# Sorting edges for a graph network: TensorE's part as a loop over two groups, another order on TensorE and VectorE

## The chip, the cores and the metric

The kernel runs on one core of one Trainium2 chip. The metric is the device time of the kernel in microseconds (us). TensorE (PE) multiplies matrices (its weight loads are listed as PEld), VectorE is DVE, ScalarE is ACT, GpSimd is POOL, SyncE is SP. Each has its own instruction stream; they meet at semaphores.

## What is computed

Two graph-network layers over 6250 nodes with 128 features and 200000 edges. The first is an attention layer, the second three rounds of message passing with edge attributes:

```python
h = relu(layernorm(x))
h = h @ W;  score = h[src] @ a_src + h[dst] @ a_dst          # per edge, segments by src
e = exp(-leaky_relu(score)) * edge_weight
x = x + elu(segment_sum(e * h[dst], src) / segment_sum(e, src))
h = relu(layernorm(x))
for i in range(3):                                            # segments by dst
    aggr = segment_sum(relu(h[src] + edge_attr), dst)
    h = bn(relu(bn((h + aggr) @ W1[i] + b1[i])) @ W2[i] + b2[i])   # relu between rounds
x = x + h
```

`dst` is sorted, `src` is not.

## The kernel before

Edges are cut into 53 groups (`GROUPS`) of 3840, 30 (`T`) to a partition. Nodes are cut into 49 blocks (`BLOCKS`) of 128. The kernel has four stages: preparation (layer norm, `h @ W`, loads), **sorting**, attention (49 blocks of source nodes, each over all 53 groups in 9 chunks), and three rounds of message passing.

The sorting gives each edge of a group a slot: the edges of one source block get slots in one column, ranked by how many edges of the same block come before. The steps of group g, with the engine, the line in the profile and the semaphore that each step raises:

- `point_blocks` (VectorE, L1377, `s_blk`): a one-hot of the edge's source block, 49 x 30 to a partition, into one of `KINDS` buffers `blk_hot`.
- `count_base` (TensorE, L1879, `s_base`): 30 matmuls of 49 columns count the edges of each block in the partitions before.
- `keep_base` (ScalarE, L994, `s_base_kept`) copies the counts from PSUM into `rank_parts`.
- `count_before` (VectorE, L1403 and L1406, `s_scan`) finds equal blocks earlier in the partition; it needs the ranks of group g-1 done (`s_ranked`). The multiply at L1428 (`s_scan`) masks the counts by the one-hot.
- `sum_ranks` (TensorE, L1887, `s_ranked`): 78 matmuls of 30 columns against the identity add up the parts.
- `keep_rank` (ScalarE, L999, `s_rank`) copies the ranks out.
- `point_slots`: a one-hot of the slot, 14 of 30 edges by VectorE (L1396, `s_dpos`), 16 by ScalarE (L1009, L1013, `s_pos`).
- `place_rows` (VectorE, L1411 to L1419, `s_ridx`): the row in memory to which the edge's attributes go.
- `spread_fields` (VectorE, L1385, `s_fld`): five fields of the edge times the block one-hot, 7350 values to a partition, into one of two buffers.
- `fill_slots` (TensorE, L1899 and L1900, `s_perm`): 60 matmuls of 128 columns put the fields into slots; it needs `spread_fields` and both parts of `point_slots`.
- `keep_rows` (ScalarE, L1021 and L1024, `s_meta`) copies and stores the result, `turn_slots` (TensorE, L1908 and L1909, two fp32 products, `s_rowt`) transposes it, `keep_slots` (ScalarE, L1035 and L1036, `s_rowc`) keeps it. L1035 is left out from group 36 (`BUCKETS`) on, as are the last two operations of `place_rows`.

The order of the work on each engine is written out by hand, as the functions below show. ScalarE's is `keep_rank(g)`, `keep_base(g+1)`, `point_slots(g)`, `keep_rows(g-1)`, `keep_slots(g-2)` and isn't changed. The programs of VectorE, ScalarE and TensorE for the sorting are written out for all 53 groups; those of attention and message passing are loops on each engine (`Fori`), with waits on values that come from registers.

Beside the sorting, GpSimd scatters edge attributes, 128 rows at a time (`scatter_half`, L892), into a table in memory, 15 to a load (`load_half`, SyncE, L665), 1020 in all; it does so during the sorting and all through attention. On SyncE's queue the load number `SORT_LOADS` = 13 stands behind waits for the whole sorting and behind `load_windows` (L674). Message passing starts when attention and the scatters have ended.

Of the kernel before, what the change touches and what calls it, by code (L numbers as in the profile page):

```python
# [16 lines left out]
P = 128  # L17
# [4 lines left out]
BLOCKS = -(-NODES // P)  # L22
# [30 lines left out]
T = 30  # L53
GE = P * T
FULL = EDGES // GE
GROUPS = FULL + 1
# [6 lines left out]
FIELDS = 5  # L63
SORTED = 3 * BLOCKS
ALL_FIELDS = FIELDS * BLOCKS
KINDS = 3
BEFORE = T - 1
HALF_T = T // 2

# [107 lines left out]
def build(nc, x, src, dst, edge_attr, edge_weight, W, a, W1, b1, g_mlp, be_mlp, W2, b2, g_out, be_out, out):  # L177
    ctx = ExitStack()
    with ctx:
# [1085 lines left out]
        def _(vec):  # L1265
# [107 lines left out]
            def point_blocks(g):  # L1373
                if g >= KINDS:
                    vec.wait_ge(s_fld, g - KINDS + 1)
                    vec.wait_ge(s_base, g - KINDS + 1)
                vec.tensor_tensor(blk_hot[g % KINDS][:, :, :], iota_b[:, :, :], hi_bf[:, g, :].unsqueeze(1).to_broadcast([P, BLOCKS, T]),  # L1377
                                  ALU.is_equal).then_inc(s_blk, 1)
# [10 lines left out]
            def point_slots(g):  # L1389

                if g >= 2:
                    vec.wait_ge(s_perm, g - 1)
                if g == 1:
                    vec.wait_ge(s_nodes, FIRST_ROWS)
                vec.wait_ge(s_rank, g + 1)
                vec.tensor_tensor(pos_hot[g % 2][:, 0:BY_VECTOR, :], iota_one[:, :].unsqueeze(1).to_broadcast([P, BY_VECTOR, P]),  # L1396
                                  rank[:, g, 0:BY_VECTOR].unsqueeze(2).to_broadcast([P, BY_VECTOR, P]), ALU.is_equal).then_inc(s_dpos, 1)
# [21 lines left out]
                vec.copy_predicated(to, left_over[:, g, :].bitcast(I32), trash_row[:, :]).then_inc(s_ridx, 1)  # L1419

            point_blocks(0)
            for g in range(GROUPS):

                count_before(g)
                if g + 1 < GROUPS:
                    point_blocks(g + 1)
                vec.wait_ge(s_base_kept, W_STEPS + g + 1)
                vec.tensor_tensor(rank_parts[:, 0:BLOCKS, :], rank_parts[:, 0:BLOCKS, :], blk_hot[g % KINDS][:, :, :], ALU.mult).then_inc(s_scan, 1)  # L1428
                if g >= 1:
                    point_slots(g - 1)  # L1430
                    place_rows(g - 1)
                    spread_fields(g - 1)
                if g == FAR_AT:

                    vec.wait_ge(s_far, FAR_LOADED)
                    vec.tensor_reduce(far_flag[:, :], far_by_group[:, :, :], AX.X, ALU.max).then_inc(s_raw_used, 1)
            point_slots(GROUPS - 1)
            place_rows(GROUPS - 1)
            spread_fields(GROUPS - 1)


            vec.wait_ge(s_ridx, GROUPS)
# [401 lines left out]
        def _(pe):  # L1844
# [26 lines left out]
            pe.wait_ge(s_h_kept, FILLS)  # L1871


            def count_base(g):
                pe.wait_ge(s_blk, g + 1)
                if g >= 2:
                    pe.wait_ge(s_base_kept, W_STEPS + g - 1)
                for t in range(T):
                    ins = pe.matmul(ps[:, g % 2, 0:BLOCKS], tri[:, :], blk_hot[g % KINDS][:, :, t], start=(t == 0), stop=(t == T - 1))  # L1879
                ins.then_inc(s_base, 1)  # L1880

            def sum_ranks(g):
                pe.wait_ge(s_scan, 2 * g + 2)
                if g >= 2:
                    pe.wait_ge(s_rank, g - 1)
                for b in range(BLOCKS + BEFORE):
                    ins = pe.matmul(ps[:, 6 + g % 2, 0:T], ident_bf, rank_parts[:, b, :], start=(b == 0), stop=(b == BLOCKS + BEFORE - 1))  # L1887
                ins.then_inc(s_ranked, 1)

            def fill_slots(g):  # L1890
                pe.wait_ge(s_fld, g + 1)
                pe.wait_ge(s_pos, 2 * g + 2)
                pe.wait_ge(s_dpos, g + 1)
                if g >= 2:
                    pe.wait_ge(s_meta, 2 * g - 2)
                of = field[g % 2]
                for t in range(T):
                    hot = pos_hot[g % 2][:, t, :]
                    pe.matmul(ps[:, 2 + g % 2, 0:P], of[:, 0:P, t], hot, start=(t == 0), stop=False)  # L1899
                    ins = pe.matmul(ps[:, 2 + g % 2, P:2 * P], of[:, ALL_FIELDS - P:ALL_FIELDS, t], hot, start=False, stop=(t == T - 1))  # L1900
                ins.then_inc(s_perm, 1)

            def turn_slots(g):

                pe.wait_ge(s_meta, 2 * g + 2)
                if g >= 2:
                    pe.wait_ge(s_rowc, g - 1)
                pe.matmul(ps[:, 4 + g % 2, 0:SORTED], stage[:, 0, :], to_slot[:, :], start=True, stop=False)  # L1908
                pe.matmul(ps[:, 4 + g % 2, 2 * BLOCKS:SORTED], stage[:, 1, :], to_weight[:, :], start=False, stop=True).then_inc(s_rowt, 1)  # L1909

            pe.wait_ge(s_const, 7)
            count_base(0)
            for g in range(GROUPS):
                if g + 1 < GROUPS:
                    count_base(g + 1)
                sum_ranks(g)
                if g >= 1:
                    fill_slots(g - 1)
                if g >= 2:
                    turn_slots(g - 2)  # L1920
            fill_slots(GROUPS - 1)
            turn_slots(GROUPS - 2)
            turn_slots(GROUPS - 1)
# [222 lines left out]
```

## Time and profile before

| | |
|---|---|
| time, median of 3 runs | 4141.78 us (4141.09 to 4141.86) |
| the profiled execution | 4146.3 us |
| its span, first to last instruction | 4144.6 us |
| busy share of the span: PE, DVE, ACT, POOL | 94%, 86%, 74%, 70% |
| mean granted clock of TensorE | 0.957 of 2.4 GHz |

The profile is of one execution. Busy time is the time in which at least one instruction of the engine runs. A matmul's end is modelled, and matmuls overlap, so a busy TensorE need not be at its peak. The granted clock is a share of full speed and has two levels, 1.00 (2.4 GHz) and 0.50 (1.2 GHz).

### The profile page before, as it was taken

Reading aid. Unit: us, or ns where it says so; the run is one execution under the profiler, and the core shown is the slowest. Engines: PE = TensorE matmul, PEld = TensorE weight load, DVE = VectorE, ACT = ScalarE, POOL = GpSimd, SP = SyncE. Lnnn points to the kernel's source line nnn. Section 1 sums busy time; section 2 is a strip of 40 time slices with the busy share of each in tenths; the row PEclk is TensorE's granted clock in tenths of the full one; section 3 lists DMA queues with packets and bytes.
Section 4 is the critical chain, followed back from the end, with each engine's and each line's share of the span. In section 5 each row is a group of like instructions: output and inputs, shape, how many; then the busy total and the mean of one; then the engine's idle time right before and its main releaser. Section 6 shows DMA issues by size and latency. Waiting matters only on the chain.

```text
span 4144.6 us, 151501 instructions
## 1 busy us (share of the span) xinstructions
PE 3882.9 (94%) x50473; PEld 3752.4 (91%) x50475; DVE 3559.5 (86%) x6822; ACT 3083.5 (74%) x7853; POOL 2896.2 (70%) x2598
## 2 busy tenths in 40 slices
PE   3899996999999999979999999899999989999998
PEld 3899996999999999969999999689999968999996
DVE  7799984777777777778888888789999978999997
ACT  3799984677777777767777767678878867888886
POOL 2288884777777777766777777367777736777773
PEclk7788898999999999989999999999999999999999
DMA  9988889897999888969899999689999957999995
GB/s 142 236 267 269 270 270 341 227 248 247 254 244 251 257 249 247 249 200 305 311 319 316 306 324 319 191 279 319 318 308 315 316 182 268 315 312 317 312 322 186
DMA packets 710002, 1132.45 MB, mean 273 GB/s; under 512 B 157402, under 2 KB 535084, under 8 KB 709564
## 3 DMA queue, kind: packets, MB, share of 16 engines
q1 hardware_dynamic: 493068, 787.26, 56.6%
q10 hardware_dynamic: 133200, 176.14, 17.4%
q0 software_dynamic: 83552, 166.66, 12.7%
q8 instruction: 110, 1.80, 0.2%
q14 instruction: 72, 0.59, 0.0%
HBM read 883.83 MB, written 246.33 MB: 273 GB/s over the span
## 4 chain that ended last, share of the span: by engine, by line
PE 40%; POOL 33%; issue 11%; DMA 7%; SPq 5%; DVE 3%; ACT 1%; DVEq 0%; POOLq 0%; ACTq 0%; PEld 0%; PEldq 0%
POOL attr_by_slot L892 30%; PE ps L2028 17%; PE ps L2048 12%; PE ps L2072 6%; POOL unit_x L956 3%; DMA unit_x<-gin_rows,unit_src 3%; PE ps L2051 2%; PE ps L2119 2%; DMA src_row<-rows_by_group 1%; DMA attr_by_slot<-late_attr,late_ridx 1%; PE ps L2062 1%; DMA abuf<-in_edge_attr 1%; SPq L645 1%; SPq L674 1%; SPq L669 1%
## 5 line engine op out<-in xcount | busy, mean ns | idle before, releaser
L956 POOL DMA_INDIRECT unit_x<-gin_rows,unit_src x1449 | 1465.2, 1011 | 497.9 <-issue 343.8
L892 POOL DMA_INDIRECT attr_by_slot<-abuf,ridx x1020 | 1290.0, 1265 | 459.6 <-issue 309.3
L2028 PE MATMUL ps<-x_parts,src_turned 128*128 128x128 bf16 x15876 | 1138.1, 221 | 25.1 <-ACT ps L1173 23.1
L2028 PEld LDWEIGHTS ps<-x_parts,src_turned 128*128 128x128 fp8e4 x15876 | 949.8, 99 | 71.2 <-issue 28.1
L1173 ACT ACTIVATE ps<-sums 128x512 f32<-128x512 f32 x1512 | 825.5, 546 | 198.8 <-DMA sums<-attr_by_slot 74.3
L1080 ACT ACTIVATE val<-ps,val 128x128 f32<-128x128 f32 x2597 | 720.0, 376 | 180.7 <-DVE val L1527 180.7
L1683 DVE TENSOR_TENSOR dst_hot<-ps,dl_slot 128x896 fp32r<-128x896 f32 x756 | 816.0, 1079 | 0.1
L1951 PE MATMUL ps<-val,src_hot 128*128 128x129 f32 x5194 | 693.5, 283 | 1.7 <-DVE sums L1467 1.2
L2048 PE MATMUL ps<-all_split_msg,dst_hot 128*128 128x256 f32 x3528 | 651.7, 305 | 16.2 <-DVE all_split_msg L1690 16.2
L1181 ACT ACTIVATE all_split_msg<-ps 128x512 fp32r<-128x512 f32 x1008 | 544.0, 540 | 147.7 <-PE ps L2028 125.5
L1690 DVE SCALAR_TENSOR_TENSOR all_split_msg<-ps,all_split_msg 128x512 fp32r<-128x512 f32 x1008 | 607.8, 615 | 18.5 <-ACT all_split_msg L1181 13.4
L1951 PEld LDWEIGHTS ps<-val,src_hot 128*128 128x128 f32 x5194 | 619.3, 192 | 2.2 <-DVE sums L1467 1.3
L1938 PE MATMUL ps<-h_win,turned_hot 128*128 128x130 bf16 x7791 | 585.5, 221 | 36.0 <-ACTq L1083 17.8
L1938 PEld LDWEIGHTS ps<-h_win,turned_hot 128*128 128x128 bf16 x7791 | 503.7, 97 | 42.6 <-issue 26.9
L2048 PEld LDWEIGHTS ps<-all_split_msg,dst_hot 128*128 128x128 f32 x3528 | 481.4, 191 | 20.1 <-issue 12.5
L1940 PE MATMUL ps<-s_parts,turned_hot 128*128 (+1 forms) x2597 | 433.2, 167 | 0.0
L1519 DVE TENSOR_TENSOR src_hot<-iota_one,low 128x768 f32<-128x768 f32 (+1 forms) x441 | 416.1, 944 | 0.0
L2072 PE MATMUL ps<-unit_hot,unit_attr 128*128 128x64 f32 x2898 | 345.6, 271 | 0.0
L2072 PEld LDWEIGHTS ps<-unit_hot,unit_attr 128*128 128x128 f32 x2898 | 341.0, 192 | 0.0
L1515 DVE TENSOR_REDUCE z<-ps 128x6 f32<-128x24 f32 (+1 forms) x490 | 83.5, 179 | 265.7 <-PE ps L1940 264.9
L1453 DVE TENSOR_SCALAR turned_hot<-turned_hot,lane_one 128x1536 bf16<-128x1536 bf16 (+1 forms) x441 | 267.7, 607 | 19.2 <-DMA turned_hot<-rows_by_block 19.2
L1713 DVE TENSOR_TENSOR unit_attr<-unit_attr,unit_x 128x896 f32<-128x896 f32 x207 | 225.4, 1089 | 65.9 <-DMA unit_x<-gin_rows,unit_src 65.8
(268 smaller groups left out, 5771.0 us busy)
## 6 DMA issues: line engine op xcount, KB each, us to landing
sums<-attr_by_slot SPq DMA_DIRECT2D x756, 448.0 KB
turned_hot<-rows_by_block ACTq DMA_DIRECT2D x392, 384.0 KB
attr_by_slot<-zeros SPq DMA_DIRECT2D x36, 3136.0 KB
unit_attr<-in_edge_attr SPq DMA_DIRECT2D x204, 448.0 KB
abuf<-in_edge_attr SPq DMA_DIRECT2D x68, 960.0 KB
src_turned<-src_hots SPq DMA_DIRECT2D x504, 112.0 KB
src_row<-rows_by_group SPq DMA_DIRECT2D x252, 112.0 KB
src_hots<-src_turned SPq DMA_DIRECT2D x252, 112.0 KB
```

What stands on the lines that cost most here:

```text
L892: pool.indirect_dma_start(out=attr_table, out_offset=bass.IndirectOffsetOnAxis(ap=ridx[:, g, t0 + t:t0 + t + 1], axis=0), in_=abuf[:, k % ...
L956: pool.indirect_dma_start(out=unit_x[:, half_place(k), t, :], out_offset=None, in_=gin_rows[n], in_offset=bass.IndirectOffsetOnAxis(ap=uni ...
L1080: ins = act.activation(val[:, slot, t, 0:D], given(slot, t)[:, 0:D], ACT.Copy, scale=val[:, slot, t, D:SUM])
L1173: act.activation(ps[:, BANK[h], 0:tiles * D].rearrange("p (b d) -> p b d", d=D), attr[:, first:first + tiles, :], ACT.Copy).then_inc(s_see ...
L1181: act.activation(to, ps[:, BANK[h], 0:tiles * D].rearrange("p (b d) -> p b d", d=D), ACT.Relu).then_inc(s_msg, 1)
L1683: vec.tensor_tensor(dst_hot[:, HOT[c], :, :], iota_ps.unsqueeze(1).to_broadcast([P, G_TILES, P]), dl.rearrange("p o b -> p (o b)").unsquee ...
L1690: vec.scalar_tensor_tensor(split_msgs[n][:, SPLIT_PLACES[n][c], 1, inner, :], ps[:, BANK[h], 0:tiles * D].rearrange("p (b d) -> p b d", d= ...
L1938: pe.matmul(to[:, 0:ROW], turned_hot[:, 0, at:at + P], window_of(g)[:, part * ROW:(part + 1) * ROW], start=(t % 3 == 0 and part == 0), sto ...
L1951: ins = pe.matmul(ps[:, 6, 0:SUM], src_hot[:, slot, t, :], val[:, slot, t, :], start=(c == 0 and t == 0), stop=(c == A_CHUNKS - 1 and t == ...
L2028: ins = pe.matmul(ps[:, BANK[h], k * D:(k + 1) * D], src_turned[:, b * P:(b + 1) * P], x_parts[:, part, b, :], start=False, stop=(k == til ...
L2048: ins = pe.matmul(ps[:, 7, 0:2 * D].rearrange("p (k d) -> p k d", d=D), dst_hot[:, HOT[c], b % G_TILES, :], split_msgs[n][:, SPLIT_PLACES[ ...
L2072: ins = pe.matmul(ps[:, 6, 0:U_WINDOW], unit_attr[:, half_place(k), t, :], unit_hot[:, half_place(k), t, :], start=(t == 0), stop=(t == ti ...
```

## The change

`KINDS` goes from 3 to 2: two buffers of block one-hots. On VectorE, `spread_fields(g)` comes right behind the multiply of group g, ahead of `point_slots(g)` and `place_rows(g)`, and all three come in turn g of the loop in place of turn g+1; `point_blocks` runs two groups ahead in place of one and stands behind `spread_fields(g)`. On TensorE, `count_base(g+2)` stands between `fill_slots(g-1)` and `turn_slots(g-2)`, and groups 4 to 49 are a loop of 23 turns over two groups each. Inside it the waits are on values computed from the loop's register; buffers and PSUM banks go by the static `k`.

```diff
--- before.py
+++ after.py
@@ -63,7 +63,8 165.46:595.25 429.79, 426.18 (x7744) 424.71 (x7741) 397.30 (x421) 405.13 (x1019) 372.25 (x162) 0.87 0.83 279
 FIELDS = 5
 SORTED = 3 * BLOCKS
 ALL_FIELDS = FIELDS * BLOCKS
-KINDS = 3
+KINDS = 2
+FIRST_LOOPED = 4
 BEFORE = T - 1
 HALF_T = T // 2
 
@@ -1419,24 +1420,21 165.46:595.25 429.79, 426.18 (x7744) 424.71 (x7741) 397.30 (x421) 405.13 (x1019) 372.25 (x162) 0.87 0.83 279
                 vec.copy_predicated(to, left_over[:, g, :].bitcast(I32), trash_row[:, :]).then_inc(s_ridx, 1)
 
             point_blocks(0)
+            point_blocks(1)
             for g in range(GROUPS):
 
                 count_before(g)
-                if g + 1 < GROUPS:
-                    point_blocks(g + 1)
                 vec.wait_ge(s_base_kept, W_STEPS + g + 1)
                 vec.tensor_tensor(rank_parts[:, 0:BLOCKS, :], rank_parts[:, 0:BLOCKS, :], blk_hot[g % KINDS][:, :, :], ALU.mult).then_inc(s_scan, 1)
-                if g >= 1:
-                    point_slots(g - 1)
-                    place_rows(g - 1)
-                    spread_fields(g - 1)
+                spread_fields(g)
+                if g + KINDS < GROUPS:
+                    point_blocks(g + KINDS)
+                point_slots(g)
+                place_rows(g)
                 if g == FAR_AT:
 
                     vec.wait_ge(s_far, FAR_LOADED)
                     vec.tensor_reduce(far_flag[:, :], far_by_group[:, :, :], AX.X, ALU.max).then_inc(s_raw_used, 1)
-            point_slots(GROUPS - 1)
-            place_rows(GROUPS - 1)
-            spread_fields(GROUPS - 1)
 
 
             vec.wait_ge(s_ridx, GROUPS)
@@ -1871,53 +1869,68 165.46:595.25 429.79, 426.18 (x7744) 424.71 (x7741) 397.30 (x421) 405.13 (x1019) 372.25 (x162) 0.87 0.83 279
             pe.wait_ge(s_h_kept, FILLS)
 
 
-            def count_base(g):
+            def count_base(g, k=None):
+                k, steady = (g, g >= 2) if k is None else (k, True)
                 pe.wait_ge(s_blk, g + 1)
-                if g >= 2:
+                if steady:
                     pe.wait_ge(s_base_kept, W_STEPS + g - 1)
                 for t in range(T):
-                    ins = pe.matmul(ps[:, g % 2, 0:BLOCKS], tri[:, :], blk_hot[g % KINDS][:, :, t], start=(t == 0), stop=(t == T - 1))
+                    ins = pe.matmul(ps[:, k % 2, 0:BLOCKS], tri[:, :], blk_hot[k % KINDS][:, :, t], start=(t == 0), stop=(t == T - 1))
                 ins.then_inc(s_base, 1)
 
-            def sum_ranks(g):
+            def sum_ranks(g, k=None):
+                k, steady = (g, g >= 2) if k is None else (k, True)
                 pe.wait_ge(s_scan, 2 * g + 2)
-                if g >= 2:
+                if steady:
                     pe.wait_ge(s_rank, g - 1)
                 for b in range(BLOCKS + BEFORE):
-                    ins = pe.matmul(ps[:, 6 + g % 2, 0:T], ident_bf, rank_parts[:, b, :], start=(b == 0), stop=(b == BLOCKS + BEFORE - 1))
+                    ins = pe.matmul(ps[:, 6 + k % 2, 0:T], ident_bf, rank_parts[:, b, :], start=(b == 0), stop=(b == BLOCKS + BEFORE - 1))
                 ins.then_inc(s_ranked, 1)
 
-            def fill_slots(g):
+            def fill_slots(g, k=None):
+                k, steady = (g, g >= 2) if k is None else (k, True)
                 pe.wait_ge(s_fld, g + 1)
                 pe.wait_ge(s_pos, 2 * g + 2)
                 pe.wait_ge(s_dpos, g + 1)
-                if g >= 2:
+                if steady:
                     pe.wait_ge(s_meta, 2 * g - 2)
-                of = field[g % 2]
+                of = field[k % 2]
                 for t in range(T):
-                    hot = pos_hot[g % 2][:, t, :]
-                    pe.matmul(ps[:, 2 + g % 2, 0:P], of[:, 0:P, t], hot, start=(t == 0), stop=False)
-                    ins = pe.matmul(ps[:, 2 + g % 2, P:2 * P], of[:, ALL_FIELDS - P:ALL_FIELDS, t], hot, start=False, stop=(t == T - 1))
+                    hot = pos_hot[k % 2][:, t, :]
+                    pe.matmul(ps[:, 2 + k % 2, 0:P], of[:, 0:P, t], hot, start=(t == 0), stop=False)
+                    ins = pe.matmul(ps[:, 2 + k % 2, P:2 * P], of[:, ALL_FIELDS - P:ALL_FIELDS, t], hot, start=False, stop=(t == T - 1))
                 ins.then_inc(s_perm, 1)
 
-            def turn_slots(g):
+            def turn_slots(g, k=None):
+                k, steady = (g, g >= 2) if k is None else (k, True)
 
                 pe.wait_ge(s_meta, 2 * g + 2)
-                if g >= 2:
+                if steady:
                     pe.wait_ge(s_rowc, g - 1)
-                pe.matmul(ps[:, 4 + g % 2, 0:SORTED], stage[:, 0, :], to_slot[:, :], start=True, stop=False)
-                pe.matmul(ps[:, 4 + g % 2, 2 * BLOCKS:SORTED], stage[:, 1, :], to_weight[:, :], start=False, stop=True).then_inc(s_rowt, 1)
+                pe.matmul(ps[:, 4 + k % 2, 0:SORTED], stage[:, 0, :], to_slot[:, :], start=True, stop=False)
+                pe.matmul(ps[:, 4 + k % 2, 2 * BLOCKS:SORTED], stage[:, 1, :], to_weight[:, :], start=False, stop=True).then_inc(s_rowt, 1)
 
             pe.wait_ge(s_const, 7)
+            def sort_group(g, k=None):
+                at = g if k is None else k
+                sum_ranks(g, k)
+                if k is not None or g >= 1:
+                    fill_slots(g - 1, None if k is None else at - 1)
+                if k is not None or g + 2 < GROUPS:
+                    count_base(g + 2, None if k is None else at + 2)
+                if k is not None or g >= 2:
+                    turn_slots(g - 2, None if k is None else at - 2)
+
+            LOOPS = (GROUPS - 2 - FIRST_LOOPED) // 2
             count_base(0)
-            for g in range(GROUPS):
-                if g + 1 < GROUPS:
-                    count_base(g + 1)
-                sum_ranks(g)
-                if g >= 1:
-                    fill_slots(g - 1)
-                if g >= 2:
-                    turn_slots(g - 2)
+            count_base(1)
+            for g in range(FIRST_LOOPED):
+                sort_group(g)
+            with pe.Fori(0, LOOPS) as i:
+                for k in range(FIRST_LOOPED, FIRST_LOOPED + 2):
+                    sort_group(2 * i + k, k)
+            for g in range(FIRST_LOOPED + 2 * LOOPS, GROUPS):
+                sort_group(g)
             fill_slots(GROUPS - 1)
             turn_slots(GROUPS - 2)
             turn_slots(GROUPS - 1)
```

## Rows read from the trace of the kernel before

**Rows 1.** Busy time by stretch: steady sorting, attention. Columns as in the first line.
```profile
core 0: us, PE busy (x) PEld busy (x) DVE busy (x) ACT busy (x) POOL busy (x), PEclk, DMA share, GB/s
...
165.46:595.25 429.79, 426.18 (x7744) 424.71 (x7741) 397.30 (x421) 405.13 (x1019) 372.25 (x162) 0.87 0.83 279
742.20:1808.60 1066.40, 1065.88 (x14571) 1060.44 (x14571) 830.72 (x2616) 770.53 (x2897) 828.37 (x782) 1.00 0.88 246
```

**Rows 2.** Waits, 165.46 to 595.25 us: us in total, times, longest.
```profile
DVE hi_before L1403 <- PE ps L1887: 28.8, 32, 5.0
ACT rank L999 <- PE ps L1887: 18.0, 26, 3.7
```

**Rows 3.** Timeline of VectorE, one group: start, us, engine, line, operation.
```profile
312.20 0.19 DVE L1403 SCALAR_TENSOR_TENSOR hi_before<-hi_bf 128x30 bf16<-128x30 bf16 x1 [0.83 <-PE ps L1887]
...
313.81 0.92 DVE L1428 TENSOR_TENSOR rank_parts<-rank_parts,blk_hot 128x1470 bf16<-128x1470 bf16 x1
314.65 2.02 DVE L1396 TENSOR_TENSOR pos_hot<-iota_one,rank 128x1792 bf16<-128x1792 f32 x1
...
317.35 3.98 DVE L1385 TENSOR_TENSOR field<-blk_hot,fld 128x7350 bf16<-128x7350 bf16 x1
321.25 0.18 DVE L1403 SCALAR_TENSOR_TENSOR hi_before<-hi_bf 128x30 bf16<-128x30 bf16 x1
```

**Rows 4.** Timeline of ScalarE, the same group.
```profile
312.20 0.20 ACT L999 ACTIVATE rank<-ps 128x30 f32<-128x30 f32 x1 [0.64 <-PE ps L1887]
...
321.30 0.25 ACT L999 ACTIVATE rank<-ps 128x30 f32<-128x30 f32 x1
```

**Rows 5.** Timeline of ScalarE, a late group.
```profile
588.74 0.20 ACT L999 ACTIVATE rank<-ps 128x30 f32<-128x30 f32 x1 [0.72 <-PE ps L1887]
...
597.74 0.26 ACT L999 ACTIVATE rank<-ps 128x30 f32<-128x30 f32 x1
```

**Rows 6.** Busy time of two groups, from rank pass to rank pass.
```profile
300.05:310.04 9.99, 9.99 (x175) 9.99 (x173) 9.16 (x11) 9.33 (x24) 8.77 (x5) 0.83 1.03 360
310.04:318.71 8.67, 8.67 (x176) 8.67 (x174) 7.71 (x11) 7.86 (x24) 7.45 (x5) 1.00 1.06 365
```

**Rows 7.** Busy time inside them: part of a rank pass, its fill, the next fill.
```profile
300.05:301.75 1.70, 1.70 (x70) 1.70 (x68) 1.50 (x1) 1.56 (x5) 1.70 (x1) 1.00 0.88 298
...
302.05:307.02 4.97, 4.97 (x67) 4.97 (x63) 4.71 (x7) 4.78 (x14) 4.05 (x4) 0.69 1.06 369
...
312.02:315.67 3.65, 3.65 (x66) 3.65 (x63) 3.43 (x5) 3.47 (x9) 2.95 (x3) 1.00 1.06 363
```

**Rows 8.** Timeline of TensorE, from the turn to the rank pass.
```profile
307.02 0.47 PE L1908 MATMUL ps<-to_slot,stage 128*128 128x147 f32 x2
...
307.48 2.74 PE L1879 MATMUL ps<-blk_hot,tri 128*128 128x49 bf16 x30
310.04 2.13 PE L1887 MATMUL ps<-rank_parts,sums 128*128 128x30 bf16 x78
```

**Rows 9.** Timeline after the sorting: GpSimd's wait for a load, SyncE's queue.
```profile
675.99 0.96 POOL L892 DMA_INDIRECT attr_by_slot<-abuf,ridx  x1 [26.36 <-DMA abuf<-in_edge_attr]
...
626.05 40.34 SPq L674 DMA_DIRECT2D h_win<-att_rows  x35
```

**Rows 10.** TensorE's sequencer by line (ns min/median/max); the instruction queue.
```profile
L1996 PEldq COMPARE_BRANCH  x45: 76/208/231, 767.2 to 1787.1; - x45
...
L2102 PEldq COMPARE_BRANCH  x99: 76/208/226, 1919.6 to 4077.6; - x99
...
L2020 PEldq ALU_OP  x1188: 32/32/36, 1900.2 to 4076.2; - x198
...
L1893 PEldq EVENT_SEMAPHORE  x53: 51/51/1623, 102.3 to 609.3; - x53
...
q8 instruction: 110, 1.80, 0.2%
```

**Rows 11.** Waits, 88 to 165.46 us.
```profile
PE ps L1887 <- issue: 6.7, 4, 3.0
```

## The prediction

> **What bounds the kernel now.** I read the stages first, as stretches of the span [rows 1]. From 742 to 1809 us (attention) TensorE is busy 1065.88 of 1066.40 us, and that stage is not edited. The edit lies in the sorting, 53 groups between 88 us and about 618 us. In its steady part, from the rank pass of group 6 at 165.46 us to that of group 51 at 595.25 us, it takes 429.79 / 45 = 9.55 us a group. All three engines look full there (TensorE 426.18, VectorE 397.30, ScalarE 405.13 of 429.79), so busy shares don't tell which one sets the pace.
>
> The list of waits does [rows 2]: in those 430 us VectorE waits 32 times for TensorE's rank pass (28.8 us) and ScalarE 26 times (18.0 us). TensorE waits for almost nobody. TensorE is the bound, by a few tenths of a us a group.
>
> How far could the others go? Between two of VectorE's first operations of a group with no wait between them lie 321.25 - 312.20 = 9.05 us [rows 3]; for ScalarE it is 321.30 - 312.20 = 9.10 us, and 597.74 - 588.74 = 9.00 us in the late groups, which keep no target rows [rows 4, 5]. So the floor is 9.1 us for about 32 of the 45 groups and 9.0 us for the last 13: 9.07 us in the mean.
>
> TensorE's own length varies by group: 9.99 us at a mean granted clock of 0.83 and 8.67 us at 1.00, with the same instructions [rows 6]. Inside the slow one [rows 7] the clock is 1.00 in the first 1.70 us of the rank pass, then 0.50 (the 1.2 GHz level), and the fill that follows takes 4.97 us at a mean of 0.69, against 3.65 us at 1.00. The mean clock of 0.87 over these 430 us [rows 1] says that (1 - 0.87) / 0.5 = 26% of the time, 2.5 us a group, is at the lower level. What TensorE did before the fall: turn_slots, 30 count matmuls of 49 columns (2.74 us), then the rank pass of 78 matmuls of 30 columns (2.13 us), that is about 4.7 us of narrow work without a break [rows 8].
>
> Does a shorter sorting shorten the kernel? GpSimd's scatters run on to the end of attention and are as much on the chain as TensorE, so they have to move too. They do: GpSimd waits 26.36 us for the next load of edge attributes (begins again at 675.99 us), and this load stands on SyncE's queue behind the 35 window loads that begin at 626.05 us, once the last group is sorted [rows 9]. So the load comes x us earlier when the sorting ends x us earlier. GpSimd's scatters before it come earlier only by about half of that, since it makes one per 2.7 us during sorting (162 in 430 us) and one per 1.4 us after (782 in 1066 us) [rows 1]; the other half comes out of the 26 us wait. So x goes through to the end one to one.
>
> **The change, part by part.**
>
> *Order on TensorE.* Before: ranks(g), fill(g-1), turn(g-2), count(g+2). After: ranks(g), fill(g-1), count(g+2), turn(g-2). Not one matmul more or less; turn_slots (two fp32 products, about 0.46 us) moves from ahead of the counts to between counts and ranks. The 4.7 us of narrow work become 2.6 us and 2.0 us with fp32 products between. The trace before has no such order, so I bound it: if the clock falls as now, nothing changes (9.55 us a group); if it never falls, a TensorE group is 8.67 us and the floors of the other engines decide. I take half-way in frequency: in half of the groups the pace is the floor, in the other half the clock still falls, but later in the group, and costs half of the present 1.3 us: 8.67 + 0.65 + 0.2 (for the register work below) = 9.5 us. Mean (9.07 + 9.5) / 2 = 9.28 us: gain 45 x (9.55 - 9.28) = 12.1 us. Ends: 0 us, and 45 x (9.55 - 9.07) = 21.6 us.
>
> *The loop.* 23 turns of two groups stand for groups 4 to 49; groups 0 to 3 and 50 to 52 stay written out. It adds one compare-and-branch per turn (208 ns median on TensorE's sequencer in the attention loop) and one register operation (32 ns) for most waits, ten waits a group; a wait's own instruction (51 ns) was there before [rows 10]. What hides it is the sequencer running ahead of the array: the attention loop has 45 such branches and register waits of its own and idles 0.52 us in 1066 [rows 1]. The one tight place is the step from ranks to fill, four waits behind matmuls that start every 27 ns (2.13 us / 78) [rows 8]: I count 0.2 us there. Against a floor of 9.1 us and 8.67 us of work it is covered; where TensorE sets the pace it is in the 9.5 above. Bounds: 0, and all in the open, 10 x (0.032 + 0.051) + 0.208 / 2 = 0.93 us a group.
>
> *Instructions fetched.* Early on TensorE stops in mid-pass for nothing that the trace shows, 4 times, 6.7 us [rows 11]; I read this as instructions that come late while the queues are full. All of it lies before 165 us, in groups that the new program also runs for the first time (0 to 3 written out, 4 and 5 the first turn of the loop). So no gain: 0, at most these 6.7 us. That a loop of this size stays on the engine is shown by the instruction queue: 110 packets in the whole run, fewer than one for each of the 45 + 99 branches in TensorE's present loops [rows 10].
>
> The Trainium skill speaks against a loop here ("Runtime: NRT & Kernel Launch", Instruction fetch mechanics): a taken branch to a target outside the window of two pages has to fetch it before it goes on. By that rule each of 22 jumps back would stall; the page also gives TensorE four times the instruction memory of the others. The packet count of this trace disagrees with a fetch per turn for the attention loop, whose body (14571 matmuls in 46 blocks, 317 a turn) is nearly as long as the new one (2 x 170).
>
> *VectorE's order and two buffers of block one-hots.* No operation added. spread_fields(g) (3.98 us) moves ahead of point_slots(g), so that it covers the 2.1 us of the rank pass that point_slots(g) waits for; both then come in group g instead of g+1. VectorE's sum stays 9.05 us [rows 3]. The new wait in the loop is point_slots(g) for rank(g); behind it on VectorE are place_rows(g), count_before(g+1) and the multiply that ranks(g+1) needs. By the starts in rows 3 point_slots and place_rows take 317.35 - 314.65 = 2.7 us, count_before about 0.8 (half of 313.81 - 312.20, the other half being the one-hots) and the multiply 0.84: 4.4 us after the ranks are there, and TensorE has fill, counts and turn to do meanwhile, 8.67 - 2.0 = 6.6 us: 2 us to spare, where it was about 4. The third buffer isn't missed: one-hots of g+2 are written after the spread of g, whose counts ended long before. The gates of the fill by spread_fields go (a few us of TensorE's waits, inside the sum above). spread(g) now needs fill(g-2) ended: about 5 us after ranks(g-1) at the low clock, just when VectorE gets there; its 0.5 us of slack covers that.
>
> *Start.* Ranks of group 1 are held back behind spread(0), 3.98 us, by some 3 us. But the first fill waits for that same spread in the old order too, so only the ranks (2.1 us) come between. Cost 0 to 2.1 us; I take 1.
>
> *End.* The last fill needs ScalarE's position one-hots of group 52 in either order, so spreading earlier gains about 0.
>
> Sum: -12.1 + 1 = -11.1 us on a profiled execution of 4146.3 us (span 4144.6), the same on the median of 4141.78 us of the runs, which lies 4.5 us lower: 4141.8 - 11.1 = about 4131 us.
>
> **Rivals.**
>
> 1. *The clock falls as before.* For it: 2.5 us a group at the low level is a lot, and the work is the same; against: the unbroken narrow stretch is halved. TensorE stays the bound; fill gates and register work nearly cancel: -3 to +8 us, about 4143 us.
> 2. *The register work opens a gap (slower).* Place: ranks to fill, four waits with a register operation each, 4 x 0.083 = 0.33 us, plus the branch. If the clock isn't helped every tenth counts: 46 x 0.33 = +15 us, 4157 us. With the clock at 1.00 throughout it would decide only above 9.55 - 8.67 = 0.9 us. Against it: the attention loop's missing idle; but its matmuls are wider.
> 3. *The jump back misses the instructions (slower).* 22 jumps at the 1.7 us (6.7 / 4) that an early stop takes are +37 us, 4179 us, less where the sequencer is ahead.
> 4. *Everything works.* The clock hardly falls and the floors are reached: -18 to -22 us, 4122 us.
> 5. *Startup stops go or move.* Up to 6.7 us either way; it adds to any of these.
>
> **How the numbers follow.** A measurement here can tell about 0.2%, 8.3 us, from no change. Chances: forecast (gain of 8 to 18 us) 0.41; rival 4, 0.12; rival 1, 0.29; rival 2, 0.13; rival 3, 0.05. Faster: 0.41 + 0.12 = 0.53. Same: rival 1 and a third of rival 2 (a gap below 0.2 us) = 0.33. Slower: the rest, 0.14. The range leaves out half of rival 4 and rival 3 and the worst of rival 2: 4120 to 4153 us; the forecast's own is 4124 to 4134 us.
>
> **What the profile after would show.** Groups of 9.1 to 9.5 us in place of 9.55 in the mean, the granted clock of the steady sorting at 0.93 or more in place of 0.87; VectorE's wait moved from count_before to point_slots; almost no wait of TensorE for spread_fields; window loads on SyncE's queue starting near 615 us instead of 626.05, and GpSimd's 26 us wait some 5 us shorter. Wrong if the clock stays at 0.87 (rival 1), if TensorE idles for issue between ranks and fill (rival 2) or after count and turn at every second group (rival 3). Attention's 1066.4 / 46 = 23.2 us a block must not move.

## The result and the profile after

| | before | after |
|---|---|---|
| median of 8 runs each, one chip | 4140.59 us (4136.54 to 4141.86) | 4172.34 us (4167.23 to 4180.67) |
| ratio, 95% interval | | 1.0079 (1.0068 to 1.009) |
| span of the profiled execution | 4144.6 us | 4174.5 us |
| one group of the steady sorting | 9.55 us | 407.97 / 45 = 9.07 us |
| granted clock there | 0.87 | 0.95 |
| GpSimd's scatters in these 45 groups | 162 | 141 |
| window loads begin on SyncE's queue | 626.05 us | 658.47 us |

The change costs 0.8%. The part that it edits got faster, by as much as rival 4 said; what follows it starts later. "Windows" below are the 35 `load_windows` transfers into `h_win`, without which attention can't go on. The same two stretches after, by busy time (the second is attention less its slower beginning), answer to [rows 1]:

```profile
core 0: us, PE busy (x) PEld busy (x) DVE busy (x) ACT busy (x) POOL busy (x), PEclk, DMA share, GB/s
164.85:572.82 407.97, 403.52 (x7743) 400.89 (x7742) 399.31 (x422) 399.22 (x1021) 356.62 (x141) 0.95 0.75 252
775.00:1835.00 1060.00, 1056.71 (x14468) 1050.60 (x14466) 826.48 (x2601) 762.82 (x2871) 822.86 (x779) 1.00 0.87 246
```

The sorting gained 21.8 us, and attention is as full as it was. But GpSimd has the same busy share (0.87) for 21 scatters fewer, and the DMA engines move 252 GB/s in place of 279. The waits of the same stretch (us in total, times, longest) answer to [rows 2]: VectorE's 32 waits for the rank pass are gone; left are one other wait for TensorE and eight short ones of the position one-hots for ScalarE's ranks.

```profile
DVE sums L1386 <- PE ps L1901: 4.2, 1, 4.2
...
DVE pos_hot L1397 <- ACT rank L1000: 1.8, 8, 0.3
```

Where it was lost is seen between the sorting and attention. The last matmul of the last fill starts at 595.4 us, 22 us earlier than before (617.6 us). TensorE then waits 18.86 us for the start of attention (17.75 us before), does what windows loaded earlier allow, and stops (timeline of TensorE):

```profile
623.82 2.24 PE L1964 MATMUL ps<-val,src_hot 128*128 128x129 f32 x12
668.26 0.48 PE L1951 MATMUL ps<-h_win,turned_hot 128*128 128x130 bf16 x3 [42.20 <-issue]
```

Before, once attention had begun (637.14 us), its longest stop in these blocks was 7.19 us. What it lacks now are the windows, `h_win`. The timeline of SyncE's queue after:

```profile
593.06 0.33 SPq L666 DMA_DIRECT2D abuf<-in_edge_attr  x1
593.44 29.95 SPq L651 DMA_DIRECT2D attr_by_slot<-zeros  x3
623.43 13.14 SPq L666 DMA_DIRECT2D abuf<-in_edge_attr  x1
636.62 11.24 SPq L651 DMA_DIRECT2D attr_by_slot<-zeros  x2
658.47 32.68 SPq L675 DMA_DIRECT2D h_win<-att_rows  x35
```

The queue takes its issues in order: load 11 of edge attributes (`abuf`), the clears that follow each `load_half` (zeros written to the table of slots), load 12, its clears, some 10 us of value loads, and only then the windows. The same place of the kernel before, first in its queue, then in its chain of work that ended last (start, us, what):

```profile
566.66 0.33 SPq L665 DMA_DIRECT2D abuf<-in_edge_attr  x1
567.03 16.70 SPq L650 DMA_DIRECT2D attr_by_slot<-zeros  x3
```


```profile
601.41 3.63 DMA attr_by_slot<-abuf,ridx
605.06 0.33 SPq L665
605.44 0.53 SPq L650
606.02 6.73 SPq L650
612.79 1.00 SPq L669
...
624.62 0.84 SPq L669
626.05 2.25 SPq L674
```

So before, too, the windows were not waiting for the sorting, whose last step (`keep_slots` of group 52) began at 619.4 us while the queue was still busy with value loads. They waited for a scatter, the 165th (landed 605.04 us), on which load 12 waits since it reuses that buffer. After, the scatters have fallen behind: load 11, which waits in the same way for the 150th, enters the queue at 593.06 instead of 566.66 us, and its clears hold the queue for 29.95 us instead of 16.70, until 623.4 us. The 165th scatter starts at 609.9 instead of 601.4 us, and by then isn't what holds load 12. From load 12 to the windows lie 35.0 us instead of 21.0: load 12 takes 13.14 us to issue (0.33 before), its clears 11.24 (7.3 before). Together +18.4 and +14.0 = +32.4 us. Of these, 21.0 us arrive at attention's last matmul (1830.6 instead of 1809.6 us). The span is 29.9 us longer; the other 8.9 us lie in message passing, which isn't edited and whose length differs by up to 22 us among the ten traces of this document, so that the nearness of 32.4 and 29.9 is partly chance.

Why the scatters are late is seen with GpSimd's and VectorE's timelines of one group side by side:

```profile
300.19 4.43 POOL L893 DMA_INDIRECT attr_by_slot<-abuf,ridx  x1 [0.30 <-issue]
304.92 2.58 POOL L893 DMA_INDIRECT attr_by_slot<-abuf,ridx  x1 [0.30 <-issue]
307.81 1.23 POOL L893 DMA_INDIRECT attr_by_slot<-abuf,ridx  x1 [0.30 <-issue]
309.34 4.43 POOL L893 DMA_INDIRECT attr_by_slot<-abuf,ridx  x1 [0.30 <-issue]
```

```profile
299.79 3.98 DVE L1386 TENSOR_TENSOR field<-blk_hot,fld 128x7350 bf16<-128x7350 bf16 x1
303.81 0.93 DVE L1378 TENSOR_TENSOR blk_hot<-iota_b,hi_bf 128x1470 bf16<-128x1470 bf16 x1
304.65 2.02 DVE L1397 TENSOR_TENSOR pos_hot<-iota_one,rank 128x1792 bf16<-128x1792 f32 x1
```

A scatter takes 0.97 us when nothing hinders it. One begun at 300.19, while `spread_fields` runs (to 303.77), ends 0.85 us after it. The next starts at 304.92, but `point_slots` began at 304.65: it ends at 307.50, again 0.83 us after that operation. One fits in before the next `spread_fields`: three a group in 36 of the groups, four in 8. Before, `spread_fields` came last in the group, with the short operations of the next one and VectorE's wait between it and the next `point_slots`, and GpSimd made four in 29 groups and three in 15.

### The profile page after: what moved, and what is told of

Its sections match the earlier page's. It is cut to its first block, busy times and chain, and to the rows that moved or that the text cites. A ratio compares the mean times of both kernels' runs of the same rounds, so it can differ in the third digit from the quotient of the medians.

```text
span 4174.5 us, 151687 instructions
## 1 busy us (share of the span) xinstructions
PE 3865.4 (93%) x50473; PEld 3731.5 (89%) x50475; DVE 3560.3 (85%) x6822; ACT 3073.8 (74%) x7853; POOL 2894.8 (69%) x2598
## 4 chain that ended last, share of the span: by engine, by line
PE 42%; POOL 24%; issue 13%; DVE 8%; DMA 6%; ACT 4%; SPq 2%; DVEq 0%; ACTq 0%; POOLq 0%; PEld 0%; PEldq 0%
POOL attr_by_slot L893 20%; PE ps L2041 16%; PE ps L2061 12%; PE ps L2085 6%; POOL unit_x L957 4%; PE ps L2064 2%; ACT pos_hot L1010 2%; DMA unit_x<-gin_rows,unit_src 2%; DMA src_row<-rows_by_group 2%; PE ps L2132 2%; DMA attr_by_slot<-late_attr,late_ridx 2%; DVE pos_hot L1397 1%; DVE sums L1386 1%; DVE field L1386 1%; PE ps L1964 1%
## 5 line engine op out<-in xcount | busy, mean ns | idle before, releaser
L2061 PEld LDWEIGHTS ps<-all_split_msg,dst_hot 128*128 128x128 f32 x3528 | 480.9, 191 | 21.8 <-issue 9.5
```

Of the source, the lines that this page charges most:

```text
L2061: ins = pe.matmul(ps[:, 7, 0:2 * D].rearrange("p (k d) -> p k d", d=D), dst_hot[:, HOT[c], b % G_TILES, :], split_msgs[n][:, SPLIT_PLACES[ ...
```

## The experiments

All were timed in three rounds beside the kernel before; its median was 4142.08 us for the first four and 4140.44 us for the others (single runs 4127 to 4157 us). The expectations weigh four explanations. Queue theory: fewer scatters bring load 12, and with it the windows behind it on SyncE's queue, in late. Gap theory: how many scatters GpSimd makes depends on the width of VectorE's gaps between long operations. Fetch theory: TensorE's stop is instructions that come late behind the loop. Clock theory: the narrow matmuls without a break bring the low clock.

### TensorE's sorting written out

```diff
-            for g in range(FIRST_LOOPED):
-                sort_group(g)
-            with pe.Fori(0, LOOPS) as i:
-                for k in range(FIRST_LOOPED, FIRST_LOOPED + 2):
-                    sort_group(2 * i + k, k)
-            for g in range(FIRST_LOOPED + 2 * LOOPS, GROUPS):
+            for g in range(GROUPS):
                 sort_group(g)
```

> The changed kernel with TensorE's sorting program written out for all 53 groups, no loop; VectorE's order, the two buffers and TensorE's new order stay. Queue theory (GpSimd makes 3 scatters per group in place of 4 because point_slots now follows spread_fields almost at once; so load 12 of the edge attributes and the window loads behind it on SyncE's queue come late, and attention with them): nothing changes, 4172 us within 5, steady sorting still about 9.07 us a group, window loads again start near 658 us. Fetch theory (TensorE's stop of 42 us at 626 us is instructions that come late behind the loop): the stop goes, 4120 to 4131 us.

Measured: 4163.84 us, ratio 1.0059 (1.0043 to 1.0074), an interval that overlaps the changed kernel's (the median is 8.5 us lower, in another set of runs). The busy row, and the instruction queue of the page, which takes 50 packets in the changed kernel:

```profile
163.00:572.96 409.96, 401.82 (x7743) 399.15 (x7742) 400.01 (x422) 400.10 (x1022) 359.32 (x141) 0.96 0.76 253
```

```profile
q8 instruction: 110, 1.80, 0.2%
```

9.11 us a group, 141 scatters, windows at 658.05 us: the same kernel without the loop. The loop is not the loss, nor the gain of the sorting.

### The new order on TensorE alone

The kernel before, with only this:

```diff
             count_base(0)
+            count_base(1)
             for g in range(GROUPS):
-                if g + 1 < GROUPS:
-                    count_base(g + 1)
                 sum_ranks(g)
                 if g >= 1:
                     fill_slots(g - 1)
+                if g + 2 < GROUPS:
+                    count_base(g + 2)
                 if g >= 2:
                     turn_slots(g - 2)
```

> The kernel before with one edit: on TensorE count_base(g+2) stands between fill_slots(g-1) and turn_slots(g-2), written out. Clock theory of the prediction: a mean granted clock near 0.95 and about 9.1 us a group in the steady sorting, in place of 0.87 and 9.55; without it 9.55 us and 4141 us. Queue theory: VectorE's order is the old one, GpSimd keeps nearly 4 scatters per group, load 12 comes no later than in the kernel before, and the gain of the sorting (up to 20 us) comes through: 4120 to 4135 us. Fetch theory: the program is written out, so also 4120 to 4131 us.

Measured: 4154.78 us, ratio 1.003 (1.0015 to 1.0046), slower than before. Busy row, SyncE's queue, and one wait of TensorE:

```profile
163.55:581.74 418.19, 405.94 (x7743) 402.50 (x7742) 397.35 (x421) 402.88 (x1022) 363.55 (x151) 0.94 0.79 263
```

```profile
616.58 0.33 SPq L665 DMA_DIRECT2D abuf<-in_edge_attr  x1
616.95 17.21 SPq L650 DMA_DIRECT2D attr_by_slot<-zeros  x2
641.64 38.46 SPq L674 DMA_DIRECT2D h_win<-att_rows  x35
```

```profile
PE ps L1899 <- DVE field L1385: 4.9, 13, 0.6
```

The pace is 418.19 / 45 = 9.29 us and the clock 0.94, with VectorE's order untouched. The scatters fall from 162 to 151 all the same. What got shorter is time in which VectorE was idle: it waits 16 times for the rank pass (14.9 us) instead of 32 times (28.8 us), and the groups with a fourth scatter fall from 29 to 15. Windows come 15.6 us later, the span is 14.8 us longer. So a faster TensorE alone already costs time.

### place_rows between the two long operations

The changed kernel, with `place_rows` of the group before in the gap (called the winner below), and `place_rows(GROUPS - 1)` behind the loop:

```diff
                 spread_fields(g)
                 if g + KINDS < GROUPS:
                     point_blocks(g + KINDS)
+                if g >= 1:
+                    place_rows(g - 1)
                 point_slots(g)
-                place_rows(g)
```

> The changed kernel, loop and all, with place_rows(g-1) moved on VectorE between point_blocks(g+2) and point_slots(g), which opens 0.8 us more between spread_fields and point_slots. Queue theory: a free scatter fits into each of two gaps, 4 scatters per group in place of 3, load 12 and the window loads come 30 us or more earlier: 4115 to 4135 us. Fetch theory: 4172 us, nothing changes after the loop.

Measured: **4114.82 us, ratio 0.9927 (0.9901 to 0.9952)**, 57.5 us below the changed kernel and faster than the one before. Busy row, GpSimd, VectorE:

```profile
164.78:572.80 408.02, 402.81 (x7743) 399.93 (x7742) 399.95 (x424) 399.42 (x1021) 346.18 (x177) 0.95 0.92 312
```

```profile
301.02 3.59 POOL L893 DMA_INDIRECT attr_by_slot<-abuf,ridx  x1 [0.30 <-issue]
304.92 0.97 POOL L893 DMA_INDIRECT attr_by_slot<-abuf,ridx  x1 [0.30 <-issue]
306.19 2.08 POOL L893 DMA_INDIRECT attr_by_slot<-abuf,ridx  x1 [0.30 <-issue]
308.57 1.29 POOL L893 DMA_INDIRECT attr_by_slot<-abuf,ridx  x1 [0.30 <-issue]
```

```profile
303.80 0.92 DVE L1378 TENSOR_TENSOR blk_hot<-iota_b,hi_bf 128x1470 bf16<-128x1470 bf16 x1
...
305.41 2.02 DVE L1397 TENSOR_TENSOR pos_hot<-iota_one,rank 128x1792 bf16<-128x1792 f32 x1
```

`point_slots` starts at 305.41 instead of 304.65. The scatter that starts at 304.92, as in the changed kernel, now has 0.5 us before it and takes 0.97 us; in the changed kernel it took 2.58. That makes four in every group, 177 in place of 141, at the same VectorE load and the same pace of 9.07 us. SyncE's waits now show that the sorting sets the windows at last; the second fence is its queue:

```profile
SPq L702 <- ACT low L1037: 25.8, 1, 25.8
SPq L666 <- DMA attr_by_slot<-abuf,ridx: 20.6, 1, 20.6
```

```profile
553.29 0.33 SPq L666 DMA_DIRECT2D abuf<-in_edge_attr  x1
553.67 7.25 SPq L651 DMA_DIRECT2D attr_by_slot<-zeros  x2
598.00 34.40 SPq L675 DMA_DIRECT2D h_win<-att_rows  x35
```

The first of these waits is for the last group's `low`. It is in neither trace of before and after, where SyncE waits in this place for scatters alone.

### Windows ahead of load 12

```diff
-                if k == SORT_LOADS:
+                if k == SORT_LOADS - 1:
```

> The changed kernel with the 35 window loads one place earlier on SyncE's queue, ahead of load 12 of the edge attributes. Queue theory: window loads start when the sorting has ended, near 605 us in place of 658 us, TensorE's stop of 42 us goes; GpSimd's scatters stay behind, so the end of the scatters may set the start of message passing: 4125 to 4160 us. Fetch theory: 4172 us.

Measured: 4176.62 us, ratio 1.0085 (1.0056 to 1.0113): no gain over the changed kernel. The windows did come earlier, by 25 us and not by more, because the clears of load 11 hold the queue. Load 12, now behind them, came 46.8 us later (670.18 instead of 623.43 us); the last row here is load 13:

```profile
594.93 30.46 SPq L651 DMA_DIRECT2D attr_by_slot<-zeros  x3
633.44 36.70 SPq L675 DMA_DIRECT2D h_win<-att_rows  x35
670.18 0.43 SPq L666 DMA_DIRECT2D abuf<-in_edge_attr  x1
...
680.39 12.38 SPq L666 DMA_DIRECT2D abuf<-in_edge_attr  x1
```

GpSimd then waits 81.2 us for loads between 600 and 900 us (74.1 in the changed kernel) and its last scatter starts at 1861 instead of 1850.5 us. TensorE stops for 30.21 us before 770.23 us, in place of 6.00 us before 760.53 us in the changed kernel. It stops for `lhot`, which needs the rows that GpSimd gathers behind the scatters of the next loads (`lx`, 763.2 instead of 753.4 us). These 24 us are about what the windows had gained. So late scatters cost time by two ways, late windows and late loads; this run exchanges one for the other.

### The gap kept too small

The winner (`place_rows` between the two) with `point_blocks(g + KINDS)` moved behind `point_slots(g)`, so that only the 0.8 us of `place_rows` are left in the gap. The operations are the same.

```diff
                 spread_fields(g)
-                if g + KINDS < GROUPS:
-                    point_blocks(g + KINDS)
                 if g >= 1:
                     place_rows(g - 1)
                 point_slots(g)
+                if g + KINDS < GROUPS:
+                    point_blocks(g + KINDS)
```

> As rows_between, but with point_blocks(g+2) behind point_slots(g), so that only place_rows(g-1), 0.8 us, lies between spread_fields and point_slots. Gap theory (a free scatter needs more than the 0.85 us that point_blocks left in the changed kernel; 1.6 us is enough): back to 3 scatters a group, about 141 between the rank passes of groups 6 and 51, last scatter near 1850 us, 4165 to 4178 us. If it is the place of place_rows itself that helps and not the width of the gap: 4115 us as in rows_between. Sorting pace 9.07 us in both.

Measured: 4175.23 us, ratio 1.0088 (1.0056 to 1.012).

```profile
163.54:572.16 408.62, 406.90 (x7744) 403.54 (x7743) 397.68 (x424) 399.69 (x1022) 358.78 (x134) 0.94 0.73 246
```

134 scatters at the same pace, and all of the winner's gain is gone, though `place_rows` stands in the gap here too. It was the width of the gap.

### The winner written out

The loop of TensorE taken from the winner, by the edit of the first experiment.

> rows_between with TensorE's sorting written out. What the loop itself is worth, now that the scatters no longer hold the window loads back: if its jumps and register work cost 0.2 us a group in the open, 9 us faster than rows_between; if they are hidden, the same within 3 us; if the written-out program stops for instructions, some us slower.

Measured: 4115.98 us, ratio 0.9937 (0.9914 to 0.9959); 177 scatters. With or without the loop it is the same time.

### The winner with the turn in its old place

```diff
                     fill_slots(g - 1, None if k is None else at - 1)
-                if k is not None or g + 2 < GROUPS:
-                    count_base(g + 2, None if k is None else at + 2)
                 if k is not None or g >= 2:
                     turn_slots(g - 2, None if k is None else at - 2)
+                if k is not None or g + 2 < GROUPS:
+                    count_base(g + 2, None if k is None else at + 2)
```

> rows_between with turn_slots(g-2) back ahead of count_base(g+2) on TensorE. Clock theory (the narrow stretch without a break brings the low clock): granted clock of the steady sorting back near 0.87, 9.5 us a group in place of 9.07, window loads 15 to 20 us later: 4125 to 4140 us. If VectorE's order and not TensorE's made the pace: 9.07 us and 4115 us.

Measured: 4128.01 us, ratio 0.9969 (0.9951 to 0.9987).

```profile
162.85:585.53 422.68, 421.74 (x7744) 421.04 (x7742) 402.76 (x424) 403.74 (x1021) 357.97 (x176) 0.89 0.90 305
```

```profile
SPq L702 <- ACT low L1037: 26.8, 1, 26.8
```

Moving two fp32 products behind the counts is worth 9.39 - 9.07 = 0.32 us a group, 14.7 us over 45 groups, and 13.2 us of the median: here, where SyncE waits for the sorting, it does go through to the end nearly one to one.

### Load 13 ahead of the windows

The winner with `SORT_LOADS` 14 for 13, to see whether GpSimd could use one more load.

> rows_between with load 13 of the edge attributes ahead of the window loads on SyncE's queue. GpSimd, idle from 603 to 641 us in rows_between, gets 15 scatters done there. If the last scatter sets the start of message passing: up to 15 us faster, about 4105 us, less what the window loads come later (0 to 5 us). If attention sets it: the same as rows_between within 4 us. If the pace that is tied to the same constant lets scatters crowd attention: slower.

Measured: 4134.19 us, ratio 0.9982 (0.9969 to 0.9995). GpSimd's last scatter starts 8 us earlier than in the winner (1784 against 1792 us), and the kernel is 19.4 us slower:

```profile
585.22 23.64 SPq L651 DMA_DIRECT2D attr_by_slot<-zeros  x3
621.89 39.69 SPq L675 DMA_DIRECT2D h_win<-att_rows  x35
```

The windows start 23.9 us later. The same constant also sets how far GpSimd may run ahead of attention in its scatters, so the edit moves two things: the last scatter now starts 13.5 us before attention's last matmul, in the winner 16.8 us after it. That bought little: from attention's last matmul to the first `src_row` load of message passing it is 32.8 us, in the winner 33.9 us. So attention, which begins with the windows, decides here, and not the end of the scatters.

### Side by side

| kernel | pace | clock | scatters | windows start | attention's last matmul | last scatter | median, less that of before |
|---|---|---|---|---|---|---|---|
| before | 9.55 | 0.87 | 162 | 626.1 | 1809.6 | 1825.0 | |
| order on TensorE alone | 9.29 | 0.94 | 151 | 641.6 | 1821.7 | 1838.6 | +12.7 |
| changed | 9.07 | 0.95 | 141 | 658.5 | 1830.6 | 1850.5 | +31.8 |
| changed, written out | 9.11 | 0.96 | 141 | 658.1 | 1829.2 | 1849.0 | +21.8 |
| changed, windows ahead | 9.08 | 0.95 | 142 | 633.4 | 1840.8 | 1860.7 | +34.5 |
| rows between (winner) | 9.07 | 0.95 | 177 | 598.0 | 1775.3 | 1792.1 | -27.3 |
| winner written out | 9.15 | 0.95 | 177 | 601.8 | 1778.8 | 1795.7 | -24.5 |
| winner, old turn | 9.39 | 0.89 | 176 | 610.3 | 1786.9 | 1803.8 | -12.4 |
| winner, narrow gap | 9.08 | 0.94 | 134 | 668.8 | 1843.1 | 1858.4 | +34.8 |
| winner, load 13 early | 9.07 | 0.96 | 177 | 621.9 | 1797.5 | 1784.0 | -6.3 |

From the start of the windows to attention's last matmul it is 1171 to 1184 us in nine of these kernels, whatever the pace and the scatters; only with the windows ahead of load 12 is it 1207 us, by the stop for `lhot`. From that matmul to the end it is 2325 to 2347 us. So the start of the windows orders the times, but for that one kernel, and the rest is attention varying by 13 us and message passing by 22 us. The pace doesn't order them: the changed kernel and the winner, both at 9.07 us, are 57.5 us apart.

## Why the prediction was wrong

It gave 4131 us with a range of 4120 to 4153, and 4172.34 was measured.

**The step that failed** is "so x goes through to the end one to one", in the part on what bounds the kernel. I argued it from [rows 9]: windows begin "once the last group is sorted", and GpSimd has 26.36 us of waiting there to give up. The first half was never read from a wait. The chain of the kernel before shows the windows released by a scatter, a load and its clears; and SyncE's wait for the last group, which must exist if the sorting sets the windows, is in the winner (25.8 us) and in its old turn (26.8 us), and in the traces of neither before nor after. What I took for slack of GpSimd was a wait behind these same windows. With the sorting 21.8 us shorter and the scatters alike, this step should have said 0. Even with earlier scatters only some 6 us were to be had without a shorter sorting, since before the last `keep_slots` began at 619.4 us and the windows at 626.05 us. In the winner, where the scatters no longer hold the queue, a shorter sorting does reach the windows, as the old turn shows (14.7 us of sorting, 12.3 us at the windows).

**The assumption in it** that GpSimd "makes one scatter per 2.7 us during sorting" is where the loss comes from. The number was a mean over groups of 9 to 10 us, and I kept it for groups of 9.07. With VectorE's old order the new pace already takes it from 3.6 to 3.36 scatters a group (151 / 45); VectorE's new order takes it to 3.13 (141 / 45). "VectorE's order and two buffers: no cost" holds for VectorE and TensorE and not for GpSimd. None of the five rivals had this; the chance of 0.14 for slower stood on two others that didn't occur, so that it was no part of the right answer.

The Trainium skill bears on this ("SBUF — State Buffer", the box on the "DVE blocks DMA" trap in the section on the two separate sides): a DMA issued by GpSimd has its descriptors written by GpSimd's cores, which a VectorE operation in a two-port mode locks out of their ports, so that the DMA looks blocked by VectorE. The trace agrees in effect: in the steady sorting of the changed kernel 45 scatters are issued during `spread_fields`, and they end 0.83 to 0.85 us after it (one 1.17); of 46 issued during `point_slots`, 44 do the same and two take their 0.97 us unhindered. But the Trainium skill (same page, "Who interferes with whom") lets `tensor_tensor` with two inputs hinder only GpSimd's reads and says that it was not seen to stall a DMA; here it is a `TENSOR_TENSOR` that holds nearly each of them. The measurement decides. Whether it is the scatter's reading of its row numbers (`ridx`) that is held, which that sentence would allow, no run here tells. The trace of before had the same pattern, scatters of 4.36 us beside `spread_fields` and others of 1.24 us, and I had not looked at single scatters.

**Order on TensorE** was right in kind, and its gain undersized. Taken halfway it was 12.1 us, the far end 21.6; measured 21.8. The parts are now separate: the order alone 9.55 to 9.29 at a clock of 0.94, the winner's order on VectorE with the turn in its old place 9.39 at 0.89, both 9.07 at 0.95. The order alone stays above the floor since the fill is still held by `spread_fields` (4.9 us in 13 waits, and more of the kind). The floor of 9.07 us worked out from [rows 3 to 5] was exact. Of the signs named, the pace, the clock (0.95) and VectorE's wait came as forecast; the windows were to start near 615 us and started at 658.

**The loop** and **instructions fetched**: right, 0 within what can be told, from two pairs with the loop and without (4172.34 and 4163.84 us; 4114.82 and 4115.98 us). The paces are 9.07 and 9.11 us, 9.07 and 9.15 us, so the 8.5 us of the first pair don't come from the sorting. Rivals 2 and 3 are out. The Trainium skill's rule on jumps back ("Runtime: NRT & Kernel Launch", Instruction fetch mechanics) would have made each of 22 jumps stall; no run here shows such a stall, and the instruction queue moved fewer packets with the loop (50) than without (110).

**VectorE's waits**: `point_slots` waits 1.8 us in 8 times, as foreseen. **Start**: the rank pass of group 6 is at 164.85 us (165.46 before), no loss seen where I took 1 us. **End**: not readable by itself behind the stop of 42.20 us.

**Attention** did not move in itself, as said: from the windows to its last matmul it is 1172 us, 1184 before, and it is busy 1056.71 of 1060 us. It starts later.

Open is why issuing load 12 takes 13.14 us and its clears 11.24 in the changed kernel, 0.33 and 7.3 before. They stand behind 29.95 us of other clears; that the DMA queue is still full of these is my reading and was not tried. Nor is it shown why those three clears take 29.95 us and not 16.70. What the traces show is that the DMA engines were fuller: their busy share from 595 to 620 us is 1.02 after and 0.82 before. The longer issues of load 12 and its clears are 14.0 of the 32.4 us, and the longer clears before them have a part in the other 18.4. So the path from fewer scatters to later windows is shown as a whole, by the winner and the narrow gap, and not piece by piece.

## What to carry to other kernels

Before giving a gain of one stage to the whole, find the wait by which the next stage's first transfer is released; if the queue in front of it waits for another engine's work, the gain stays where it was made. Where GpSimd issues indirect DMAs beside a full VectorE, count them per group and look at how long VectorE's stretches between its long operations are: 0.76 us more between two of them was worth 1.4% here, for no operation more or less. A faster loop can starve such a neighbour, so look at which engine used the idle time that is taken away.

## What the runs showed of the hardware that was not expected

- A scatter (0.97 us free) lasts to 0.83 to 0.85 us after the VectorE operation in whose time it is issued, in 88 of 91 cases of the changed kernel's steady sorting: 4.43 us behind `spread_fields` (3.98), 2.58 behind `point_slots` (2.02). One that starts 0.5 us ahead of `point_slots` is not held, in the winner's group shown.
- The two fp32 products of `turn_slots` placed between the counts and the ranks, and not ahead of the counts, lift the mean granted clock of the steady sorting from 0.89 to 0.95 with all else equal (winner), and from 0.87 to 0.94 in the kernel before.
- Three clears of slots hold SyncE's queue for 16.7 us at one time and 29.95 us at another, a single load for 0.33 or 13.14 us. What makes the difference was not tried.
